# Eighteen expert tiles are run between the last batch's merge and its routing steps

**Trace summary.** The page is one execution under the profiler, slowest core; times in us unless marked ns, Lnnn a source line. Parts: engine busy times, 40 slices in busy tenths (PEclk is TensorE's granted clock), DMA queues, the critical chain, the costliest instruction groups (busy, mean ns, idle before and its releaser), DMA issues.

```text
span 739.8 us, 15279 instructions
## 1 busy us (share of the span) xinstructions
PE 622.7 (84%) x5177; PEld 426.0 (58%) x5178; DVE 447.0 (60%) x1075; ACT 358.6 (48%) x690; POOL 137.6 (19%) x108
## 2 busy tenths in 40 slices
PE   3868999899989898999899979744099999999991
PEld 1532454445555554545455545424089999999991
DVE  2459665656677664658768854576345555555651
ACT  3430265555655643555655678455034444444440
POOL 3000000000000006000005313521413333333332
PEclk9785598989999975889989999965589999999997
DMA  7056002800038001026003221391223333333421
GB/s 223 1 144 86 1 2 97 136 2 2 3 116 116 22 4 47 1 94 139 12 17 128 83 52 62 96 292 48 83 37 50 57 56 50 50 51 57 55 36 17
DMA packets 54705, 48.56 MB, mean 66 GB/s; under 512 B 18848, under 2 KB 50821, under 8 KB 54650
## 3 DMA queue, kind: packets, MB, share of 16 engines
q1 hardware_dynamic: 45712, 39.20, 22.7%
q0 software_dynamic: 8608, 7.56, 6.7%
q10 hardware_dynamic: 330, 1.07, 0.4%
HBM read 31.34 MB, written 16.11 MB: 64 GB/s over the span
## 4 chain that ended last, share of the span: by engine, by line
PE 64%; DVE 15%; ACT 6%; DMA 5%; issue 4%; SPq 3%; POOL 2%; DVEq 0%; ACTq 0%; POOLq 0%
PE rings L749 11%; PE psS L749 10%; PE psO L970 9%; PE psO L874 8%; PE psS L859 8%; PE rings L830 7%; DVE mx L1191 4%; PE rings L956 4%; SPq L464 2%; POOL slots L558 1%; ACT pr L670 1%; PE rings L754 1%; DMA out<-yb,tag 1%; DVE stats L1025 1%; DMA stage<-in_w 1%
## 5 line engine op out<-in xcount | busy, mean ns | idle before, releaser
L670 ACT ACTIVATE pr<-psS 128x732 f32<-128x732 f32 x180 | 138.7, 779 | 106.1 <-PE psS L859 105.5
L1191 DVE TENSOR_REDUCE mx<-rings 128x1 f32<-128x512 f32 x192 | 127.6, 685 | 72.1 <-PE rings L830 68.7
L830 PE MATMUL rings<-kst,qst 96*128 96x512 bf16 (+1 forms) x480 | 115.1, 343 | 9.9 <-DMA kst<-parts_transposed 6.4
L874 PE MATMUL psO<-pr,val 128*32 128x183 f32 x1440 | 102.1, 359 | 11.4 <-ACT oT L678 6.0
L558 POOL DMA_INDIRECT slots<-rows,slot x20 | 23.2, 1160 | 404.9 <-DVEq L1104 399.8
L859 PE MATMUL psS<-qst,kst 100*128 100x183 bf16 x720 | 94.7, 262 | 2.6 <-DMA qst<-mrow 2.6
L569 POOL DMA_INDIRECT out<-yb,tag x42 | 65.3, 1556 | 137.8 <-DMA out<-yb,tag 111.1
L859 PEld LDWEIGHTS psS<-qst,kst 100*128 100x128 bf16 x720 | 54.5, 103 | 58.3 <-issue 44.2
L970 PE MATMUL psO<-w,hTh 128*128 x252 | 81.3, 372 | 1.3 <-DVE hTl L1261 1.3
L719 ACT ACTIVATE hTh<-rings 128x384 fp32r<-128x384 f32 x84 | 36.7, 489 | 77.7 <-PE rings L956 77.7
L830 PEld LDWEIGHTS rings<-kst,qst 96*128 96x128 bf16 (+1 forms) x480 | 39.0, 106 | 43.4 <-DVE mx L1191 13.0
(11 more groups left out here) (166 smaller groups left out, 1068.3 us busy)
## 6 DMA issues: line engine op xcount, KB each, us to landing
parts_transposed<-partsT SPq DMA_DIRECT2D x4, 1440.0 KB, 5.1
kst<-parts_transposed SPq DMA_DIRECT2D x72, 80.0 KB, 3.3
qst<-parts_transposed SPq DMA_DIRECT2D x72, 68.6 KB, 3.3
mx_in<-slots SPq DMA_DIRECT2D x42, 96.0 KB, 1.9
stage<-in_w SPq DMA_DIRECT2D x4, 768.0 KB, 4.4
stage<-in_w SPq DMA_DIRECT2D x8, 384.0 KB, 7.7
w_raw<-in_w SPq DMA_DIRECT2D x4, 768.0 KB, 13.8
rows<-in_txt SPq DMA_DIRECT2D x4, 384.0 KB, 7.4
```

The source lines that it names most:

```text
L670: act.activation(pr[:, n % 3], psS[:, n % 2, :, 0:2 * QC], ACT.Exp, scale=HD ** -0.5).then_inc(s_exp, 1)
L830: ins = pe.matmul(bank(s + (0,))[r:r + n, c:c + k1 - k0], qst[sl][0:KQ, h, t * P:t * P + n], kst[sl][0:KQ, h, k0:k1], start=True, stop=True)
L874: ins = pe.matmul(psO[32 * j:32 * j + VW, 0:QC], val[sl][:, k, h, :], rhs, start=(k == 0), stop=(k == TT - 1))
L1191: ins = dve.tensor_reduce(mx[0:n, g % 2, t, j:j + 1], bank(s + (0,))[0:n, :], AX, ALU.max)
```

**Old kernel.**

| what | before |
|---|---|
| median of 3 runs | 745.87 us (738.63 to 749.6) |
| profiled execution | 741.59 us, span 739.8 us |
| TensorE (PE) busy | 622.7 us, 84% of the span |
| VectorE (DVE) busy | 447.0 us, 60% |
| ScalarE (ACT) busy | 358.6 us, 48% |
| GpSimd (POOL) busy | 137.6 us, 19% |
| mean granted TensorE clock | 0.874 |

**Task.**

```python
h = concat(tok(x), txt)                        # 4 x 549 x 192
h = h + attn(layernorm(h))                     # 12 heads of 16, plus attention to 64 memory rows
y = layernorm(h)
probs = softmax(y @ router_w.T)                # 8 experts
weights, sel = top_k(probs, 2)
ys = gelu(y @ w1[e]) @ w2[e]                   # 192 -> 768 -> 192 for the chosen experts
h = h + sum over the two choices of weights * ys
```

**Patch.** The list of tiles is made twice: a first table of 18 tiles, which holds only tiles that the first three batches have filled, during the last batch's attention, and a second table for the other 24 tiles after the last batch's routing. The first 18 tiles enter ORDER. The head of two of them stands beside the merge of the last batch, and from then on two pieces of the last batch's gate stand inside each tile, one before the down product and one before the transposes of the hidden rows. The expert buffers hold one copy instead of two (the loaded rows and the scaled output keep two). The weight chunks are ordered anew: all chunks of w1 and three of w2, eleven instead of six, are loaded and split during the last attention batch, and four instead of nine after it. The inverse roots of the variances come from an integer guess and three Newton rounds on VectorE instead of Ln and Exp on ScalarE. The second copy of a row goes into the place of another batch's row. Buffers are laid out anew so that this fits.

```diff
+FIRST_TILES = 18
-EARLY = 6
+UP_CHUNKS = sum(w != "w2" for w, _, _ in CHUNKS)
+EARLY = UP_CHUNKS + 3
...
+    ready = [last + 1 + 2.6 * k for k in range(UP_CHUNKS)] + [last + 1.5 * units, last + 2 * units, last + 2.4 * units]
     for k in range(EARLY):
-        early += [("whi", k), ("wlo", k)] + ([("wload", k + 2)] if k + 2 < EARLY else [])
-    spread(early, (NG - G) * units + 1, NG * units)
+        for lag, s in ((0.0 if k >= 2 else -1.0, ("wload", k)), (3.0, ("whi", k)), (4.0, ("wlo", k))):
+            fill.append((ready[k] + lag, len(fill), s))
+    fill += [(NG * units - 4, len(fill) + i, ("xload", i)) for i in range(2)]
...
+    beside = [[("xT2", 0)], [("up", 0), ("gelu", 0)], [("xT2", 1)], [("hid", 0), ("high", 0), ("low", 0), ("whi", late[0])],
+              [("up", 1), ("gelu", 1), ("wlo", late[0])], [("whi", late[1]), ("wlo", late[1])], [("whi", late[2]), ("wlo", late[2])]]
+    for t in range(TT + 2):
+        if t < TT:
+            order += [("norm", e + t, l) for l in range(2)]
+        if 1 <= t <= TT:
+            order.append(("attT", e + t - 1))
+        if 2 <= t:
+            order.append(("proj", e + t - 2))
+        order += beside[t]
+    order += [("root", b, 0), ("whi", late[3]), ("wlo", late[3])] + [("root", b, x) for x in range(1, ROOT_STEPS)]
...
+    pieces = rounds + choose + rank + rest
+    for i in range(FIRST_TILES):
+        if 2 * i >= len(done) and scatters:
+            order += scatters[0:1]
+            scatters = scatters[1:]
+        order += [("xload", i + 2), ("xT2", i + 2)] + (pieces[2 * i] if 2 * i < len(pieces) else [])
+        order += [("down", i), ("total", i)] + (pieces[2 * i + 1] if 2 * i + 1 < len(pieces) else [])
+        order += [("hid", i + 1), ("high", i + 1), ("low", i + 1), ("result", i), ("acc", i), ("up", i + 2), ("gelu", i + 2)]
...
-        hg = ctx.enter_context(top("hg", [P, 2, DFF]))
-        hTh = ctx.enter_context(top("hTh", [P, 2, DFF], F32R))
-        hTl = ctx.enter_context(top("hTl", [P, 2, DFF], F32R))
+        hg = ctx.enter_context(top("hg", [P, DFF]))
+        hTh = ctx.enter_context(top("hTh", [P, DFF], F32R))
+        hTl = ctx.enter_context(top("hTl", [P, DFF], F32R))
...
+            def root(n0, n1, step):
+                v, r, t = ve[:, n0:n1], rstd[:, n0:n1], rn[:, n0:n1]
+                if step == 0:
+                    dve.wait_ge(s_chain, steps[0])
+                    link(dve.tensor_scalar(v, mv[:, n0:n1, 1], EPS, None, ALU.add))
+                    link(dve.tensor_scalar(t.bitcast(I32), v.bitcast(I32), 1, None, ALU.logical_shift_right))
+                    link(dve.tensor_scalar(r.bitcast(I32), t.bitcast(I32), -1.0, float(ROOT_GUESS), ALU.mult, ALU.add))
+                else:
+                    link(dve.scalar_tensor_tensor(out=t, in0=r, scalar=-0.5, in1=r, op0=ALU.mult, op1=ALU.mult))
+                    link(dve.tensor_tensor(t, t, v, ALU.mult))
+                    link(dve.scalar_tensor_tensor(out=r, in0=t, scalar=1.5, in1=r, op0=ALU.add, op1=ALU.mult))
...
-            with pe.Fori(0, SLOT_TILES // 2 - 1) as pair:
+            with pe.Fori(FIRST_TILES // 2, SLOT_TILES // 2 - 1) as pair:
                 for u in range(2):
                     i = 2 * pair + u
                     e, e2 = load_expert(i), load_expert(i + 2)
-                    slot_T(i + 2, u, pair + 1, True)
-                    down(i, u, e)
-                    hidden_T(i + 1, 1 - u)
-                    up(i + 2, u, e2)
+                    slot_T(i + 2, u, pair + 1)
+                    down(i, e)
+                    hidden_T(i + 1)
+                    up(i + 2, e2)
...
+            with dve.Fori(FIRST_TILES, SLOT_TILES - 2) as i:
+                slot_T(i + 2)
+                total(i)
+                low(i + 1)
```

More of the change, by code:

```diff
@@ L134, in plan @@
         ([("proj", b * TT + t - 2)] if 2 <= t else []))]
-    gate = lambda b: [("var", b), ("rstd", b)] + [s for t in range(TT + 2) for s in (
+    tiles = lambda which: [("tiles", which, x) for x in range(TABLE_STEPS)]
+    gate = lambda b: [("root", b, x) for x in range(ROOT_STEPS)] + [s for t in range(TT + 2) for s in (
         ([("ln2", b * TT + t)] if t < TT else []) +
@@ L138, in plan @@
         ([("router", b * TT + t - 2)] if 2 <= t else []))] + [
-            ("top2", b), ("chances", b), ("rank", b), ("slot", b), ("scatter", b)]
+            ("top2", b, x) for x in range(TOP2_STEPS)] + [("chances", b), ("rank", b)] + [
+                ("slot", b, x) for x in range(SLOT_STEPS)] + [("scatter", b, t) for t in range(TT)] + (tiles(0) if b == B - 2 else [])
     units, NG = TT * NC, B * G
@@ L181, in plan @@
             order.append(("keep", n // TT))
[L183 to L193, removed]
@@ L194, in plan @@
-    for k in range(E + 5, len(CHUNKS)):
-        order += [("whi", k), ("wlo", k)]
+    order += [("wload", k) for k in range(EARLY, len(CHUNKS))]
+    b, e = B - 1, B * TT - TT
+    late = range(EARLY, len(CHUNKS))
+    beside = [[("xT2", 0)], [("up", 0), ("gelu", 0)], [("xT2", 1)], [("hid", 0), ("high", 0), ("low", 0), ("whi", late[0])],
[8 more added lines that the diff above has]
+        order += beside[t]
@@ new lines, in plan @@
+    order += [("root", b, 0), ("whi", late[3]), ("wlo", late[3])] + [("root", b, x) for x in range(1, ROOT_STEPS)]
+    rounds = [([("ln2", e + t)] if t < TT else []) + ([("ln2T", e + t - 1)] if 1 <= t <= TT else []) +
+              ([("router", e + t - 2)] if 2 <= t else []) for t in range(TT + 2)]
+    choose = [[("top2", b, x)] for x in range(TOP2_STEPS)]
+    choose[-1].append(("chances", b))
+    rank = [[("rank", b)]] + [[("slot", b, x)] for x in range(SLOT_STEPS)]
+    rest = [tiles(1)[0:1] + [("pads",)]] + [tiles(1)[x:x + 1] for x in range(1, TABLE_STEPS)]
@@ new lines, in plan @@
+    pieces = rounds + choose + rank + rest
+    scatters = [("scatter", b, t) for t in range(TT)]
+    done = rounds + choose + rank
+    for i in range(FIRST_TILES):
[5 more added lines that the diff above has]
+        order += [("hid", i + 1), ("high", i + 1), ("low", i + 1), ("result", i), ("acc", i), ("up", i + 2), ("gelu", i + 2)]
@@ L196, in plan @@
+    assert not scatters and 2 * FIRST_TILES >= len(pieces)
     return order
@@ L201, with in_tail @@
         "maxT": "A", "norm": "D", "attT": "A", "proj": "D", "ln2T": "A", "router": "D", "rank": "D"}
+def in_tail(s):
+    return (s[0] in ("norm", "attT", "proj", "ln2T", "router") and s[1] >= NT - TT) or s == ("rank", B - 1)
 def ring_plan():
-    place, drains, count = {}, [], {"A": 0, "D": 0}
+    place, drain, bank, after, last, count, nth = {}, {}, {}, {}, {}, {"A": 0, "D": 0}, [0, 0]
     for s in [("mem",), ("img", 0), ("memT",)] + ORDER:
         for part, who in enumerate(JOBS.get(s[0], "")):
+            key, tail = s + (part,), in_tail(s)
             count[who] += 1
[L210 to L215, removed]
+            place[key] = len(place)
+            drain[key] = (who, count[who])
+            bank[key] = R + nth[1] % 2 if tail else nth[0] % R
+            nth[tail] += 1
+            after[key] = last.get(bank[key])
+            last[bank[key]] = key
+    return place, drain, bank, after, last
+PLACE, DRAIN, BANK, AFTER, LAST = ring_plan()
 def build(nc, a, out):
@@ L263, in build @@
         tag = sb("tag", [P, SLOT_TILES * 2])
[L265 to L274, removed]
+        with ExitStack() as early:
+            esb = lambda name, shape, dt=F32: early.enter_context(nc.sbuf_tensor(name, shape, dt))
+            patchT = esb("patchT", [P, PC, B, NIMG])
+            tokw = esb("tokw", [P, PC, D])
+            clsb = esb("clsb", [2, D])
+            pos = esb("pos", [NIMG, D])
+            wmem = [esb("wmem_a", [P, D]), esb("wmem_b", [DL + 1, D])]
+            memT = [esb("memT_a", [P, MEM]), esb("memT_b", [DL + 1, MEM])]
+            koff = esb("koff", [KM - KQ, KEYS])
+            koffb = esb("koffb", [KM - KQ, KEYS], BF16)
+            wqkv = [esb("wqkv_a", [P, 3 * D]), esb("wqkv_b", [DL + 1, 3 * D])]
+            qst, kst, val = [[], []], [[], []], [None, None]
+            val[0] = esb("val0", [P, 6, H, VW])
+            for j in range(G):
+                qst[0].append(esb(f"qst0_{j}", [P, GH, T], BF16))
+                kst[0].append(esb(f"kst0_{j}", [P, GH, KEYS], BF16))
+            qk = esb("qk", [P, 2, 2 * D])
+            qkp = esb("qk_parts", [P, 2, 3, 2 * D], BF16)
+            rest = esb("rest", [P, 2 * D])
+            partsT = esb("partsT", [P, QKC, 3, KEYS], BF16)
+            oT_even = esb("oT_even", [P, G, 2, T])
+            for j in range(G):
+                qst[1].append(esb(f"qst1_{j}", [P, GH, T], BF16))
+                kst[1].append(esb(f"kst1_{j}", [P, GH, KEYS], BF16))
+            val[1] = esb("val1", [P, 6, H, VW])
+            mx = esb("mx", [P, 2, TT, GH])
+            mt = esb("mt", [P, 2, TT, GH, 2])
+            mp = esb("mp", [P, 2, TT, GH, 4], BF16)
+            mrow = esb("mrow", [MROW + 8, T], BF16)
+            pr = esb("pr", [P, 3, 2, 2 * QC])
```

(219 more changed lines are left out.)

427 lines of the change are left out of this document (163 added, 264 removed).

**Outcome.** Run time went up by 2.4%.

The change makes the kernel slower: 762.16 us median of 4 runs (758.56 to 763.74), against 743.76 us of the kernel before, measured beside it. The ratio is 1.0238, with a 95% interval from 1.015 to 1.0327. Executions of one kernel differ by 2 to 3% with the clock that TensorE is granted (the kernel before took 730.3 us at 0.887 and 747.8 at 0.860), so medians are given over all executions of a kernel and ratios over its faster ones, and small differences between single profiles are not read here.

What follows compares the result with a forecast made beforehand. The bound was the serial chain of waits between attention and the first expert tile, 63 us with TensorE mostly idle. 38 - 8 - 3 + 1 = 28, up to 10 more; 34 off 745.9 gives 712 us, between 699 and 729.

Steps and rivals of the forecast that it cites:

- routing put beside tiles: After attention: second normalisation to tile load, 497.5 to 535.4 or 38 us, goes beside eighteen tiles lasting 79 us.
- the interleaving: In the eighteen tiles: VectorE's 16.7 us of routing stands between operations each tile waits for; half charged, 8 us.
- the added weight splits: During the last batch's attention: five more weight chunks are split, charged at 3 us.
- the roots: Inverse roots on VectorE and fewer table loads were to give back 1 or 2 us; 1 in the sum.
- The step that failed first: Start of the sum: attention ends at about 472.2 us, with only 3 us charged for more weight splitting.
- The step that failed second: Beside the eighteen tiles: charged 8 us for VectorE's routing; scatters fit mostly between GpSimd's accumulates, 1.55 of each 4.40 us.
- the shorter merge: After attention, 472.2 to 497.5: about 25 us stay serial; fewer late weights shorten it, up to 10 us more gain.
- The rival that was named: Eighteen tiles: shared in-order queues, clock 0.50, some 6.3 us each, about 746 us in all; chance within 2% 0.09.

**Why the prediction was wrong.**

**What was forecast.** 712 us, from a gain of 38 us of routing put beside tiles, less 8 for the interleaving and 3 for the added weight splits, plus 1 for the roots and some 6 for a merge that was to get shorter. It came out 18 us slower, at 762.

**The main cause.** The idea pays; what came with it costs more. The change brings three stalls. The second copies of batch 0's rows were laid into batch 3's place, so that batch 3's normalisation waits 15.8 us for a scatter. SyncE's queue holds a tile's row load behind residual stores and behind eight stores of empty rows, which stretches the first eighteen tiles to 101 us instead of 82. And the last attention batch takes 101.5 us instead of 85.4. The first two are the main cause: with both put right the same kernel went from 1.024 to 0.979 of the kernel before (725 us, interval 0.965 to 0.993). With the low weight parts left out as well it took 716 us, 0.967.

**The step that failed first: the end of attention was taken as given.** The prediction began its sum at 472 us and allowed 3 us for more weight splitting. Attention ended at 500 us in the profile: 12 us of that come before the last batch and 16 in it. One part is the wait for batch 0's scatter, which the full change shows: a line makes the normalisation of batch 3 wait for it, and a function puts the copies there. The prediction read the new layout as memory and didn't ask who is still using it. With the copies in batch 2's place alone the ratio went from 1.024 to 0.998 (746 us); that is 19 us, or 11 by the medians.

**The step that failed second: the row loads were not in the sum.** The prediction counted what VectorE and GpSimd have to do beside the tiles, and forgot the queue that feeds them. One row load came some 18 us late against the pace of the others, because SyncE first waited for the addresses of eight stores of empty rows and then issued them for 9 us, and TensorE waited 11.4 us. With those stores spread over the eight tiles that follow and the residual stores moved back, the eighteen tiles took 82.7 us.

**A term with the wrong sign: the shorter merge.** The forecast had 25 us from the end of attention to the second normalisation, or up to 10 less because the merge loses weight splits. It took 43 us (the normalisation starts at 543.6), with the change as it was and with the first two stalls put right. So the time from the end of attention to the first accumulate fell by 30 us, from 78.0 to 48.1, where the forecast had 38 and up to 10 more. Two waits of TensorE stand in that stretch: 10.7 us for the first tile's rows, which wait for batch 2's scatter, and 6.1 us at the first down product, where the program waits for the late weights. Every kernel with the change has both, of 8.5 to 11.0 and of 5.9 to 6.1 us. No run takes them away, so what they cost is not shown.

**What was right.** The routing does fit beside the tiles. From the end of attention to the last accumulate the kernel before takes 258.9 us, and with SyncE's queue in order 233 to 235 us in four kernels, some 25 us less; the prediction had 38 - 8 = 30, and more with the shorter merge. Its charge for the interleaving was right in kind: eighteen tiles took 82 us instead of 75. In the change as it was that stretch takes 252.4 us, so the queue ate 19 of the 25.

**The rival that was named fell.** It had the tiles and the routing hold each other up at a clock of 0.50. With the copies moved, the queue in order and the low parts left out, TensorE was busy for 81.98 of 82.10 us at a clock of 1.00 while both ran.

**The weight splits.** 3 us were charged; the last batch became 16 us longer, and its granted clock fell from 0.94 to 0.83. With all eleven of GpSimd's subtractions in it replaced by fills the last batch took 91.8 us in two kernels, at a clock of 0.91, against 101.5 to 104.5 in the five kernels that kept them. So they cost 9.7 us of that stretch; six of them the kernel before has too. The whole kernel gained 7 us with overlapping intervals. Part of how they cost it is visible: a VectorE instruction of 0.17 us took 3.38 beside a split of 3.43, and behind it TensorE waited 5.6 us for the normalised rows. Why the batch with fills is still 6.4 us longer than before stays open, and so does how much of all this is the lower clock.

The Trainium skill, page "SBUF — State Buffer", section "SBUF: two separate sides", says that VectorE and GpSimd share a pair of ports as an exclusive lock, held for a whole instruction, for VectorE instructions in a two-port mode, or with two inputs in SBUF against a GpSimd instruction that reads SBUF. The trace agrees: an addition of two 128x8 operands took 2.96 us and ends 0.02 us after the split beside it. The instruction of 3.38 us has one input and ends 0.03 us after its split; whether it ran in a two-port mode no run shows.

**What to carry to other kernels.**

When a change needs room, look up for each buffer that is moved into a place used before who still has to read or write there, and when that comes in the plan; a line that waits for it is a term of the sum. When work of two kinds is put into one in-order queue, list for every engine, the DMA queues too, what now stands ahead of the transfer that the critical engine waits for: eight stores in a row, and the wait for their addresses, made one step of some 4.5 us into one of 18.8, while the routing itself added 7 us to eighteen tiles. And test a large change by taking its parts back one at a time: here two small edits separate a loss of 2.4% from a gain of 2.1%.

**What was not expected of the hardware.**

A VectorE instruction on 128x5 numbers took 3.38 us beside a GpSimd subtraction of 3.43 us, and 0.17 us without it; one on 128x8 numbers (an addition in the table of tiles) took 2.96 us beside a subtraction of 3.03 us. In a batch with GpSimd fills of 1.37 us in place of the subtractions no VectorE instruction was over 0.7 us. Eight DMA issues from SyncE, each with an address that it first loads into a register, took 8.26 us, about 1 us each. Their data, 97 KB each, did not hold up the row load behind them: it landed 1.7 us after its last issue, like the others.
